# Decoder block on one core: the two heads of a pair on opposite halves of the partitions in the cross-attention steps

### What does this kernel compute?

```python
qm, km, vm = (_split_heads(t) for t in (q @ Wq.T + bq, k @ Wk.T + bk, v @ Wv.T + bv))   # x normed; context
scores = einsum('bnlh,bnph->bnlp', qm, km) / sqrt(8)
attn = softmax(where(mask, scores, -1e8), axis=-1)
out = einsum('bnlp,bnph->bnlh', attn, vm)
return out.reshape(B, L, 128) @ Wo.T + bo
```

### Which lines change?

In cross steps each head of a pair has its own stack of 48 rows, one on partitions 0 to 47 and the other on 64 to 111, with mask and maximum rows at 48 and 49 (112 and 113); the zeros for the other head are gone. A maximum bank is now one head with both halves of its queries, a score bank one head with both halves of the keys, in two products of 256 columns each. The two products of a score bank, on one half of the partitions, are issued alternately with the two of a maximum bank on the other half. The loads of a cross stack are two transfers, not three, the mask row is written to two partitions, and the first cross unit in each slot gets rows of ones in two transfers more. Constant rows at the start are written in longer pieces from a row of 2,048 elements.

```diff
-        QT = sb("QT", [P, SLOTS, 2, PAIRS, S], BF16)
-        KT = sb("KT", [P, SLOTS, PAIRS, S], BF16)
+        QK = sb("QK", [P, SLOTS, 3, PAIRS, S], BF16)
+        QT, KT = QK[:, :, 0:2], QK[:, :, 2]
...
+                def max_half(n, t):
+                    u, k = max_unit(n)
+                    j, pr, s = 1 - k % 2, k // 2, u % SLOTS
+                    r = slice(64 * j, 64 * j + HROWS + 1)
+                    last = nc.tensor.matmul(bank(3 + n % 3)[:, t * S:(t + 1) * S], QK[r, s, 0, pr, t * P:(t + 1) * P],
+                                            QK[r, s, 2, pr, :], start=True, stop=True)
+                    if t == 1:
+                        last.then_inc(m_ps, 1)
+                def score_half(i, k, kt):
+                    j, pr, s = k % 2, k // 2, i % SLOTS
+                    r = slice(64 * j, 64 * j + HROWS + 2)
+                    last = nc.tensor.matmul(bank((before(i) + k) % 3)[:, kt * S:(kt + 1) * S],
+                                            QK[r, s, 2, pr, kt * P:(kt + 1) * P], QK[r, s, 0, pr, :], start=True, stop=True)
+                    if kt == 1:
+                        last.then_inc(s_ps, 1)
...
-                        for j in range(2):
-                            last = nc.tensor.matmul(o[:, j * S:(j + 1) * S], QT[r, s, j, pr, t * P:(t + 1) * P],
-                                                    KT[r, s, pr, :], start=True, stop=True)
...
-                        last = nc.tensor.matmul(o.rearrange("p (j q) -> p j q", j=2), KT[r, s, pr, kt * P:(kt + 1) * P],
-                                                QT[r, s, :, pr, :], start=True, stop=True)
...
+                def cross_beat(i, k):
+                    ms = list(max_range(i, k))
+                    score_open(i, k)
+                    score_half(i, k, 0)
+                    for m in ms:
+                        max_open(m)
+                        max_half(m, 0)
+                    score_half(i, k, 1)
+                    for m in ms:
+                        max_half(m, 1)
...
+                    if len(ms) == 2 and is_cross(max_unit(ms[0])[0]):     # in a beat of a local unit
+                        for m in ms:
+                            max_open(m)
+                        for t in range(2):
+                            for m in ms:
+                                max_half(m, t)
+                        return
...
+                    if is_cross(u):
+                        for j in range(2):
+                            sp.dma_start(QK[64 * j:64 * j + HROWS, u % SLOTS, 0:3:2].rearrange("p n r t -> p n (r t)"),
+                                         kept.rearrange("(n s) (c j r) t -> j (s c) n (r t)", n=2, j=2, r=PAIRS)[j]
+                                         ).then_inc(st_in[u % SLOTS], 16)
+                        return
```

More of the change, by code:

```diff
@@ L23 @@
 MASK_ROW, MAX_ROW = ROWS, ROWS + 1
+HROWS = ROWS // 2
+ONE_TWICE = 1.0 + 0x3F80 / 2.0 ** 23
 WINDOWS = (0, 0, W, 2 * W)
@@ L115, in decoder_kernel @@
         eps = sb("eps", [P, TPB])
-        ones_row = sb("ones_row", [2, 512], BF16)
-        zero_row = sb("zero_row", [1, 512], BF16)
+        ones_row = sb("ones_row", [1, PAIRS * S], BF16)
         mask_r = sb("mask_r", [1, B * S], BF16)
@@ L206, in stack_in @@
         def stack_in(u):
-            return 16 * sum(4 if is_cross(e) else 3 for e in range(u % SLOTS, u + 1, SLOTS))
+            return 16 * sum(5 if B <= e < B + SLOTS else 3 for e in range(u % SLOTS, u + 1, SLOTS))
         Q_READY, CONST_ALL = 1, 3
@@ L275, in max_late_scores @@
                     return last
+                def max_half(n, t):
[13 more added lines that the diff above has]
+                        last.then_inc(s_ps, 1)
                 def max_unit_mms(n):
                     u, k = max_unit(n)
+                    max_open(n)
+                    if is_cross(u):
+                        for t in range(2):
+                            max_half(n, t)
+                        return
                     o, s = bank(3 + n % 3), u % SLOTS
                     r = slice(0, ROWS + 1)
-                    max_open(n)
-                    if is_cross(u):
-                        t, pr = k % 2, k // 2
-                        for j in range(2):
-                            last = nc.tensor.matmul(o[:, j * S:(j + 1) * S], QT[r, s, j, pr, t * P:(t + 1) * P],
-                                                    KT[r, s, pr, :], start=True, stop=True)
-                    elif k < 4:
+                    if k < 4:
                         nc.tensor.matmul(o, identb[:], causal[:].unsqueeze(1).to_broadcast([P, 4, P]),
@@ L306, in max_late_pair, with score_open @@
                         max_late_scores(m).then_inc(m_ps, 1)
-                def scores(i, k):
+                def score_open(i, k):
                     n = before(i) + k
-                    o, s = bank(n % 3), i % SLOTS
-                    r = slice(0, ROWS + 2)
                     if k == 0:
@@ L315, in scores @@
                         pe.wait_ge(s_exp, n - 2)
-                    if is_cross(i):
-                        pr, kt = k // 2, k % 2
-                        last = nc.tensor.matmul(o.rearrange("p (j q) -> p j q", j=2), KT[r, s, pr, kt * P:(kt + 1) * P],
-                                                QT[r, s, :, pr, :], start=True, stop=True)
[L320 to L332, removed]
+                def scores(i, k):
+                    o, s = bank((before(i) + k) % 3), i % SLOTS
+                    r = slice(0, ROWS + 2)
+                    score_open(i, k)
+                    c = k // 2
+                    on_pe = k % 2 == 0
+                    if on_pe:
+                        nc.tensor.matmul(o.rearrange("p (h q) -> p h q", q=W), identb[:],
+                                         tri_k[:, min(c, 1), :].unsqueeze(1).to_broadcast([P, 8, W]),
+                                         start=True, stop=False, skip_group_check=True)
+                    for x in range(4):
+                        pr = 4 * (k % 2) + x
+                        last = nc.tensor.matmul(o[:, x * P:(x + 1) * P].rearrange("p (j q) -> p j q", j=2),
+                                                KT[r, s, pr, WINDOWS[c]:WINDOWS[c] + P],
+                                                QT[r, s, :, pr, W * c:W * (c + 1)],
+                                                start=not on_pe, stop=(not on_pe or x == 3), skip_group_check=True)
                     last.then_inc(s_ps, 1)
@@ L340, in late_pair @@
                     return len(ns) == 2 and ns[1] < 8 * B and ns[0] % 8 in (4, 6)
+                def cross_beat(i, k):
+                    ms = list(max_range(i, k))
+                    score_open(i, k)
+                    score_half(i, k, 0)
[5 more added lines that the diff above has]
+                        max_half(m, 1)
                 def beat(i, k):
+                    if is_cross(i):
+                        cross_beat(i, k)
+                        return
                     scores(i, k)
@@ L348, in beat @@
                         return
-                    for m in max_range(i, k):
+                    ms = list(max_range(i, k))
+                    if len(ms) == 2 and is_cross(max_unit(ms[0])[0]):
+                        for m in ms:
+                            max_open(m)
+                        for t in range(2):
+                            for m in ms:
+                                max_half(m, t)
+                        return
+                    for m in ms:
                         max_unit_mms(m)
@@ L369, in pv @@
                                                             V[:, i % 2, PAIRS * kt + 4 * half + r, 2 * m:2 * m + 2, :],
-                                                            probs[:, 8 * half + 2 * r + kt, m * S:(m + 1) * S],
+                                                            probs[:, 8 * half + 2 * r + m, kt * S:(kt + 1) * S],
                                                             start=(half == 0 and m == 0 and kt == 0),
@@ L701, in row @@
                     act.wait_ge(mT_sb, u + 1)
-                    act.dma_start(QT[MAX_ROW:MAX_ROW + 1, u % SLOTS].rearrange("p j r t -> p (j r) t"),
-                                  mT[:, u % 2, :]).then_inc(m_row[u % 2], 16)
+                    if is_cross(u):
+                        dst = QK[HROWS + 1:P:64, u % SLOTS, 0]
+                    else:
+                        dst = QT[MAX_ROW:MAX_ROW + 1, u % SLOTS].rearrange("p j r t -> p (j r) t")
+                    act.dma_start(dst, mT[:, u % 2, :]).then_inc(m_row[u % 2], 16)
                 act.dma_start(wp[:, 0:2, :].rearrange("p n d -> p (n d)"), wpack[:, 0:2 * D]).then_inc(w_in, 16)
                 act.dma_start(wp[:, 2:4, :].rearrange("p n d -> p (n d)"), wpack[:, 2 * D:4 * D]).then_inc(wv_in, 16)
[L707 to L711, removed]
+                act.wait_ge(s_const, 1)
+                act.dma_start(KT[MAX_ROW:MAX_ROW + 1].rearrange("p s r t -> p s (r t)"),
```

(23 more changed lines are left out.)

### What does the profiler show before the change?

One profiled execution on the slowest core, in us unless ns is written; L12 is line 12 of the kernel. 1 busy time (PEld: TensorE's weight loads), 2 busy tenths in 40 slices (PEclk: granted clock), 3 DMA queues, 4 the chain that ended last, 5 costly groups with the idle time before them and its releaser, 6 DMA issues.

```text
span 302.1 us, 8593 instructions
## 1 busy us (share of the span) xinstructions
PE 276.3 (91%) x3311; PEld 178.7 (59%) x3311; DVE 221.6 (73%) x558; ACT 166.1 (55%) x333; POOL 142.0 (47%) x219
## 2 busy tenths in 40 slices
PE   6578979999899999999999999999989998999993
PEld 2445657888677777775656565555545454545551
DVE  7877645768756689887877787878663479998774
ACT  2541544555565545667777667667677833333322
POOL 7787978295594764949584400000063424330000
PEclk9997999999999999999999999999999999999998
DMA  6677566947755654334253400000000000000001
GB/s 184 190 208 216 176 189 190 286 145 233 216 177 165 186 161 151 107 117 119 95 163 119 141 5 1 3 1 3 0 3 2 1 1 9 20 17 27 20 17 35
DMA packets 34583, 30.97 MB, mean 102 GB/s; under 512 B 3020, under 2 KB 30572, under 8 KB 34416
## 3 DMA queue, kind: packets, MB, share of 16 engines
q1 hardware_dynamic: 33672, 29.99, 33.5%
q10 hardware_dynamic: 872, 0.44, 0.5%
HBM read 16.53 MB, written 13.63 MB: 100 GB/s over the span
## 4 chain that ended last, share of the span: by engine, by line
PE 66%; DVE 13%; issue 5%; POOL 4%; ACT 4%; SPq 3%; DMA 3%; ACTq 1%; DVEq 0%; POOLq 0%
PE ps L368 10%; PE ps L318 8%; PE ps L285 7%; PE ps L433 7%; PE ps L381 6%; PE ps L329 4%; DMA stack_parts<-low 3%; PE ps L408 2%; PE ps L271 2%; DVE negm L806 2%; ACT probs L633 2%; PE ps L392 2%; PE ps L324 2%; DVE probs L886 2%; DVE hm L873 2%
## 5 line engine op out<-in xcount | busy, mean ns | idle before, releaser
L806 DVE TENSOR_REDUCE negm<-ps 128x2 bf16<-128x512 f32 (+1 forms) x192 | 122.7, 689 | 47.9 <-PE ps L285 20.6
L633 ACT ACTIVATE probs<-ps 128x512 f32<-128x512 f32 x192 | 104.0, 610 | 33.5 <-PE ps L329 19.6
L318 PE MATMUL ps<-QT,KT 98*128 98x512 bf16 x128 | 47.5, 382 | 4.3 <-ACT probs L633 4.1
L285 PE MATMUL ps<-KT,QT 97*128 97x256 bf16 x256 | 47.7, 272 | 0.7 <-DVE negm L806 0.2
L433 PE MATMUL ps<-tapw,xqT 128*128 128x512 f32 x96 | 44.1, 592 | 0.0
L285 PEld LDWEIGHTS ps<-KT,QT 97*128 97x128 bf16 x256 | 23.7, 98 | 15.4 <-DVE negm L806 3.3
L1049 POOL TENSOR_TENSOR ve<-mv,eps 128x2 f32<-128x2 f32 x8 | 1.6, 196 | 64.1 <-DVE mv L843 64.1
L368 PE MATMUL ps<-probs,V 128*32 128x256 f32 x512 | 30.9, 382 | 0.7 <-ACT probs L633 0.7
L671 ACT ACTIVATE probs<-ps 128x512 f32<-128x512 f32 x16 | 9.6, 597 | 33.2 <-PE ps L433 31.0
L433 PEld LDWEIGHTS ps<-tapw,xqT 128*128 128x128 f32 x96 | 18.2, 190 | 15.0 <-issue 14.4
L329 PE MATMUL ps<-QT,KT 98*128 98x128 bf16 x256 | 23.1, 219 | 0.0
(11 more groups left out here) (135 smaller groups left out, 501.2 us busy)
## 6 DMA issues: line engine op xcount, KB each, us to landing
stack_parts<-high SPq DMA_DIRECT2D x32, 192.0 KB, 3.0
QT<-stack_parts SPq DMA_DIRECT2D x32, 192.0 KB
KT<-stack_parts SPq DMA_DIRECT2D x16, 384.0 KB
stack_parts<-mid SPq DMA_DIRECT2D x32, 128.0 KB, 2.7
stack_parts<-low SPq DMA_DIRECT2D x16, 128.0 KB, 3.1
CT<-in_ctx_t_dram SPq DMA_DIRECT2D x1, 1024.0 KB, 6.7
out_dram<-probs SPq DMA_DIRECT2D x16, 64.0 KB, 1.5
tapw<-in_taps_dram SPq DMA_DIRECT2D x1, 768.0 KB, 6.9
```

Source lines behind the costliest of these rows:

```text
L285: last = nc.tensor.matmul(o[:, j * S:(j + 1) * S], QT[r, s, j, pr, t * P:(t + 1) * P], KT[r, s, pr, :], start=True, stop=True)
L318: last = nc.tensor.matmul(o.rearrange("p (j q) -> p j q", j=2), KT[r, s, pr, kt * P:(kt + 1) * P], QT[r, s, :, pr, :], start=True, stop=True)
L633: nc.scalar.activation(probs[:, k, :], bank(n % 3), ACT.Exp, scale=SCALE).then_inc(s_exp, 1)
L806: nc.vector.tensor_reduce(dst, src, AX.X, ALU.max, negate=True).then_inc(m_max, 1)
```

### How fast was the old version?

| what | value |
|---|---|
| time, median of 2 runs | 304.09 us (303.59 to 304.59) |
| profiled execution, its time / its span | 303.88 us / 302.1 us |
| TensorE products, busy | 276.3 us (91% of the span) |
| VectorE busy | 221.6 us (73%) |
| ScalarE busy | 166.1 us (55%) |
| GpSimd busy | 142.0 us (47%) |
| score products of the cross units | from 130.4 to 239.2 us |
| maximum products of the cross units | from 106.5 to 218.2 us |
| granted TensorE clock, 140 to 220 us | 1.00 of full speed |

### What was expected?

TensorE was taken to bound the cross steps; about 9.6 us from six units and perhaps 1 us from units 6 and 7 gave 304.1 - 10.6 = 293.5 us, range 286 to 304.

### What happened to the run time?

Slower: a run takes 1.1% more time than it did.

With the change the kernel takes 306.53 us (median; 303.7 us before in the runs beside it): the ratio is 1.011, with a 95% interval of 1.007 to 1.016. It is about 1% slower, where 293.5 us, 3.5% faster, was forecast. Medians here are of all executions of a kernel; ratios and their intervals leave out those that ran slower as a whole at a lower granted clock. The profiled execution took 306.49 us, its span is 304.7 us (302.1 before). Three lines of its page: the span, the granted clock in 40 slices, and the main DMA queue (packets, MB, share of 16 engines).

What follows compares the result with a forecast made beforehand.

Steps and rivals of the forecast that it cites:

- TensorE bounds the cross units: Cross steps, 140 to 215 us: TensorE waited only 2.2 us before scores, while VectorE idled 17.0 us and ScalarE 8.4 us.
- products on opposite halves run side by side: Cross beats: if row halves of the array work at once, a beat falls from 0.44 to some 0.22 to 0.27 us.
- Six units gain 1.6 us each: Units 8 to 13, with both scores and maxima: 14.1 to an estimated 12.5 us a unit, about 9.6 us in all.
- 2.7 to 3.5: TensorE time in us freed in each cross unit by shorter beats, less the cost of returning between half and whole array.
- less what returning costs: Cross units: cost of returning between half and whole array, taken off the freed 2.7 to 3.5 us, without a size.
- The floor: VectorE in a cross unit: 10.1 us of reductions plus about 1.2 us of norm and residual, 11.3 us at least.
- Units 6 and 7 give 1 us: Units 6 and 7, where only maxima pair up: a gain of perhaps 1 us.
- the last two units and the feed-forward block nothing: End of the kernel: the last two units and the feed-forward block would gain nothing.
- The way to the other side: Cross units: halves run in turn, or some nine returns a unit cost 0.2 us and more; 306 us, no own chance.

### Why was the prediction wrong?

- *TensorE bounds the cross units, and products on opposite halves run side by side, so that a beat (a bank of scores and a bank of maxima) falls from 0.44 to 0.22 to 0.27 us.* Right. Score and maximum products start within 0.01 us of each other, and a beat takes 0.23 us. With both kinds put on the same half, everything else alike, a unit (16 beats, the cross-attention of one sequence) took 14.05 us against 13.05, and the kernel 311.7 us against 306.5 (ratios to the kernel before 1.025 and 1.011).

- *Six units gain 1.6 us each, from 14.1 to 12.5.* The first step that failed: a term mis-sized. A unit from 11 on gained 0.68 us (13.73 to 13.05), and all cross units from 9 to 15 together 3.1 us, not 9.6. At the start, 14.1 us was a mean over units of 14.6 us (9 and 10) and 13.7 (from 11 on), so 0.4 of the 1.6 was never there; at the end the unit stayed 0.55 us above the estimate. By the distances between the starts in one unit, 16 beats at 0.23 us for 0.44 free 3.4 us, as was expected (2.7 to 3.5). The transposes and projections between them, with the changes to and from the whole array, rose from 2.15 to 2.84 us, which takes 0.7 back; PV stayed at 3.73. The rest of the unit, waits and beats whose two banks did not come together, rose from 0.8 to 2.8 us, which takes 2.0 back. The prediction named the returns from half to whole array ("less what returning costs") but gave them no number in the sum. It looked for the waits at VectorE alone: halving the reductions lowered the unit only to 12.60 us, while TensorE's idle time until exps rose from 2.8 to 6.3 us (140 to 215 us). So TensorE, in order, stands before exps as well; no run took ScalarE's work away, so how the waits divide stays open. The floor itself was sized rightly: beside the reductions VectorE spends 0.35 + 0.42 + 0.41 us a unit on the norm and the residual, 1.2 us as estimated.

- *Units 6 and 7 give 1 us, the last two units and the feed-forward block nothing.* Both failed, and with the loads they turn the gain into a loss. Units 6 and 7 (local units beside which the first cross maxima are made) lost 1.0 us: the paired issue waits for two free banks of three, where one was enough, and the next products started 0.84 us behind the reductions in place of 0.23. Put back to one bank at a time, 0.5 us returned; where the rest went is open. From the copy of unit 15's maxima to the last PV block the kernel lost 2.7 us. There scores have no maximum products beside them, so the halves give nothing, and every change between half-array and whole-array products costs: a score bank and a transpose pair took 0.32 + 0.37 us for 0.22 + 0.22. With these scores on the whole array the stretch was back to 19.2 us from 21.9, and the kernel took 304.6 us. The changes make 1.05 us of it: in two executions with half-array scores and no fall of the granted clock the stretch took 20.28 us. The fall of the clock to 0.57 (1.2 GHz for most of the time from 224 to 228 us) makes the other 1.6; three executions with a fall took 21.7 to 21.9 us. That the change brings the fall is not shown. The Trainium skill, TensorEngine Tiling (Array Packing), Key Properties, says that changing the tiling mode drains TensorE. The trace agrees in that time is lost at each change, 0.10 and 0.15 us here; whether a drain takes it, it does not show.

- *The loads.* The prediction left them out of the sum. The kernel had lost 1.8 us by the copy of unit 6's maxima (101.66 us for 99.90). Stacks for 48 neighbouring partitions keep the DMA engines longer than stacks spread over the partitions: their share from 140 to 180 us was 0.54 against 0.35, for 121 against 104 GB/s. Behind them a row of maxima landed after 5.15 us, and TensorE stood idle for it 0.6 us. With the same bytes in the same pieces, spread over both halves, the share was 0.39, that copy started within 0.2 us of its place before the change, and the kernel took 305.0 us (ratio to the kernel before 1.001, against 1.011). That the loads lengthen the DMA time is shown; how much of the 1.8 us is theirs is not, since with loads onto one half the copy came anywhere from 100.3 to 102.9 us (100.1 with them spread). The Trainium skill, SBUF — State Buffer, Door 1: The DMA port swizzle, says that partitions 0 to 63 reach only 8 of the 16 DMA-side ports. The trace agrees in kind, with the shares 0.54 and 0.39.

- *The way to the other side: halves one after another, or returns at 0.2 us and more, so that a unit keeps its 14.1 us, 306 us.* The time came out there by luck. The halves did overlap and the unit fell to 13.05 us; the loss came from places that this way does not name, the start, the paired wait and the tail.

The main cause of the measured outcome: concurrency on TensorE works, but the cross units gain only 3.1 us of the 9.6 counted on, because 2.0 of the 3.4 us freed in a unit come back as waits and 0.7 as changes between half and whole array; and the change pays more than 3.1 us elsewhere: 1.8 us before unit 6, in part for loads onto one half of the partitions, 1.0 for waiting on two banks, and 2.7 in the tail for changes between half and whole array and a fall of the clock. The side-by-side gain, the changes in the tail and the longer DMA time of the loads were each shown by a run that took that one thing away; of the paired wait only half was given back, and what makes the clock fall was not settled.

### What carries over to other kernels?

Products on two halves of the array paid here where they had a partner (13.05 us a unit, 14.05 with both on one half) and lost where they had none: count each change between half and whole array as 0.1 to 0.15 us, the sizes measured here, and keep products without a partner on the whole array. A layout that puts a tensor on one half of the partitions must be priced for its loads too. Before counting freed TensorE time as gain, look at which banks it fills in order, since the time may come back as waits for the engines that empty them.

### What did the runs show of the hardware?

- With the cross stacks loaded in transfers of 384 KB onto 48 neighbouring partitions the main DMA queue was busy for 38.1% of the span (37.3 to 38.5% in six executions), with them spread at a step of two 33.7%, for the same 30.12 MB.
- A small transfer beside such loads (a row of maxima, 8 KB) landed after 4.7 to 6.6 us in five of the six executions with the one-sided loads and stood in the chain of waits there; in the sixth, and in the execution with the spread ones, none stood in it.
- The granted clock fell to 0.57 in one stretch with TensorE busy 2.79 of the 4 us before it, and stayed at 1.00 in another execution with the same busy time before it, and in the kernel before with 2.76. The stretch around it took 20.28 us in two executions without a fall and 21.67 to 21.91 in three with one. The runs do not show what decides.
